# A graph layer and a routed expert layer: side work moved by one to eight steps, a larger scratch for indirect DMAs

### What does this kernel compute?

```python
def gnn(x, adj, W_rel, b_rel, W_root, g, b):
    h = layer_norm(x, g, b)
    conv = (adj @ h) @ W_rel + b_rel + h @ W_root
    return x + relu(conv)

def ffn(x, Wg, bg, W1, b1, W2, b2):                 # E=8, H=512, K=2
    topk_scores, topk_idx = top_k(x @ Wg.T + bg, 2)
    p = softmax(topk_scores)
    combine = sum(p[..., None] * one_hot(topk_idx, 8), axis=-2)
    return sum(combine[..., e:e+1] * (relu(x @ W1[e].T + b1[e]) @ W2[e].T + b2[e]) for e in range(8))

x = x + gnn(_layernorm(x), adj, ...)
x = x + ffn(_layernorm(x), ...)
```

### Which lines change?

The tables of steps get other numbers: quads 6 to 15 start one step later, quad 9 two; the statistics of groups 2, 3 and 4 move by 1, 1 and 8 steps, the ranking by 2, 1 and 1; the pace of the scatters and of two gathers moves by 1 to 3, and quads 0 and 1 are combined at steps 31 and 33 and no longer at 33 and 36. GpSimd waits at its end for all gathers. The scratch in which the descriptors of indirect DMAs are kept goes from 8192 to the default size.

```diff
-START = {6: 4, 7: 6, 8: 8, 9: 9, 10: 13, 11: 15, 12: 17, 13: 20, 14: 31, 15: 34}
+START = {6: 5, 7: 7, 8: 9, 9: 11, 10: 14, 11: 16, 12: 18, 13: 21, 14: 32, 15: 35}
 
 FINISH = {n: START[n | 1] + 5 + n % 2 for n in START}
-STATS = {2: 0, 3: 8, 4: 21}
-ROUTE = {2: 15, 3: 26, 4: 40}
-
-PACE_S = {1: 1, 2: 18, 3: 29, 4: 49}
-PACE_G = {0: 12, 1: 39, 2: 53, 3: 72}
-COMBINE = {0: 33, 1: 36, 2: 54, 3: 56, 4: 59, 5: 61, 6: 75, 7: 77, 8: 79, 9: 81}
+STATS = {2: 1, 3: 9, 4: 29}
+ROUTE = {2: 17, 3: 27, 4: 41}
+
+PACE_S = {1: 1, 2: 21, 3: 31, 4: 50}
+PACE_G = {0: 12, 1: 40, 2: 54, 3: 72}
+COMBINE = {0: 31, 1: 33, 2: 54, 3: 56, 4: 59, 5: 61, 6: 75, 7: 77, 8: 79, 9: 81}
@@ gpsimd
             gather(4)
+            for n in range(NQ):
+                pool.wait_ge(gathered[n], 2 * GT * 16)
@@ kernel
-    nc = bacc.Bacc("TRN2", target_bir_lowering=False, num_devices=1, dynamic_dma_scratch_size=8192)
+    nc = bacc.Bacc("TRN2", target_bir_lowering=False, num_devices=1)
```

### What did one profiled run look like?

How to read it: one execution, slowest core, us unless ns; L and a number is a source line. 1 busy time by engine, 2 the same in 40 slices (tenths; PEclk the granted TensorE clock), 3 DMA queues, 4 the chain that set the end, 5 groups by cost and what they waited for, 6 DMA issues and landing times.

```text
span 449.0 us, 12153 instructions
## 1 busy us (share of the span) xinstructions
PE 360.0 (80%) x3927; PEld 316.1 (70%) x3927; DVE 298.0 (66%) x1023; ACT 241.6 (54%) x519; POOL 252.1 (56%) x263
## 2 busy tenths in 40 slices
PE   2879785689988897778989989898999999998000
PEld 2778274569887897777769978776999877986000
DVE  4987897975758389796867667942687433766522
ACT  1885982257757975756447656443555434542000
POOL 3000670077731740777447777777777770677773
PEclk9997955799989999999999989999999999999655
DMA  8992177143139442332463755466589763534522
GB/s 259 370 389 91 42 238 189 26 118 89 55 92 163 100 95 64 100 96 70 108 120 95 130 143 133 105 142 132 142 143 178 186 128 91 111 103 123 187 88 64
DMA packets 86539, 59.47 MB, mean 132 GB/s; under 512 B 57426, under 2 KB 78546, under 8 KB 85844
## 3 DMA queue, kind: packets, MB, share of 16 engines
q1 hardware_dynamic: 78292, 41.92, 37.0%
q0 software_dynamic: 8192, 16.79, 13.9%
HBM read 19.61 MB, written 28.38 MB: 107 GB/s over the span
## 4 chain that ended last, share of the span: by engine, by line
PE 47%; DVE 23%; POOL 9%; issue 9%; ACT 7%; DMA 3%; POOLq 0%; DVEq 0%; SPq 0%; ACTq 0%
PE PH L1033 7%; POOL YG L366 7%; PE PY L1057 7%; PE PY L1062 6%; PE PY L1058 6%; PE PH L1035 5%; PE PH L1034 5%; DVE HL L608 4%; PE PB L950 3%; POOL rows L351 2%; ACT N L784 2%; PE PY L1049 2%; DVE STI L418 2%; ACT X L777 2%; ACT N L766 2%
## 5 line engine op out<-in xcount | busy, mean ns | idle before, releaser
L351 POOL DMA_INDIRECT rows<-XHL,IDX x128 | 125.9, 984 | 124.0 <-DVE IDX L580 85.8
L366 POOL DMA_INDIRECT YG<-yrows,IDX x128 | 121.9, 952 | 66.0 <-issue 48.8
L608 DVE SCALAR_TENSOR_TENSOR HL<-PH,HH 128x512 f16<-128x512 f32 (+1 forms) x168 | 108.1, 672 | 75.2 <-ACT HH L841 72.9
L841 ACT ACTIVATE HH<-PH 128x512 f16<-128x512 f32 (+1 forms) x168 | 95.9, 581 | 53.1 <-PE PH L1035 49.8
L1033 PE MATMUL PH<-XT,W1H 128*128 128x256 f16 (+1 forms) x396 | 103.6, 263 | 14.1 <-issue 7.2
L1058 PE MATMUL PY<-W2H,HL 128*128 x652 | 114.9, 220 | 0.0
L1057 PE MATMUL PY<-W2H,HH 128*128 x652 | 114.7, 220 | 0.0
L1034 PE MATMUL PH<-XT,W1H 128*128 128x256 f16 (+1 forms) x396 | 102.5, 260 | 0.0
L1035 PE MATMUL PH<-XT,W1L 128*128 128x256 f16 (+1 forms) x396 | 102.3, 260 | 0.0
L1062 PE MATMUL PY<-W2L,HH 128*128 x652 | 100.3, 220 | 0.0
L849 ACT ACTIVATE YB<-PY 128x256 f32<-128x256 f32 x84 | 31.6, 377 | 90.0 <-PE PY L1062 87.9
(11 more groups left out here) (192 smaller groups left out, 488.2 us busy)
## 6 DMA issues: line engine op xcount, KB each, us to landing
yrows<-YB SPq DMA_DIRECT2D x37, 256.0 KB
rows<-XT SPq DMA_DIRECT2D x2, 2496.0 KB, 12.5
YG<-in_w SPq DMA_DIRECT2D x2, 2048.0 KB, 11.9
out<-X SPq DMA_DIRECT2D x16, 256.0 KB
X<-in_x SPq DMA_DIRECT2D x3, 1024.0 KB, 5.4
ADJ<-in_adj SPq DMA_DIRECT2D x32, 64.0 KB, 2.8
rows<-XHL,IDX POOLq DMA_INDIRECT x128, 2.3
YG<-yrows,IDX POOLq DMA_INDIRECT x128, 2.6
```

Of the source, the lines that this page charges most:

```text
L351: nc.gpsimd.indirect_dma_start(rows[g % 2], bass.IndirectOffsetOnAxis(ap=IDX[:, col:col + 1], axis=0), XHL[:, src:src + 2 * P].bitcast(F32 ...
L366: nc.gpsimd.indirect_dma_start(YG[g % 2][:, dst:dst + P], None, yrows[g], bass.IndirectOffsetOnAxis(ap=IDX[:, col:col + 1], axis=0)).then_ ...
L608: nc.vector.scalar_tensor_tensor(layer(HL[:, at:at + 2 * BW], p), layer(PH[p % 2 * 2 + h][:, :], p), 0.0, layer(HH[:, at:at + 2 * BW], p), ...
L841: nc.scalar.activation(layer(HH[:, at:at + 2 * BW], p), layer(PH[p % 2 * 2 + h][:, :], p), ACT.Relu).then_inc((hia_made, hib_made)[h], 1)
```

### What were the times without the change?

| | us |
|---|---|
| median of 3 runs | 450.9 |
| lowest, highest | 450.03, 452.92 |
| the profiled execution, its own time | 450.9 |
| its span in the profile | 449.0 |
| PE busy | 360.0 (80%) |
| DVE busy | 298.0 (66%) |
| POOL busy | 252.1 (56%) |
| ACT busy | 241.6 (54%) |

### What was predicted before the run?

TensorE was taken to set the pace to step 72, GpSimd's gathers behind it. From 450.9 us, 3.5 (quad 9) and 1 (statistics) came off and 2 (late scatter) went on: 448.4 us, range 442.5 to 453.5.

### Faster or slower?

Run time went up by 1.2%.

The kernel after the change takes 456.04 us (median; 455.80 to 457.34) against 451.53 us (450.03 to 452.92) of the kernel before, a ratio of 1.0121 with a 95% interval of 1.0083 to 1.0161: slower by 5.5 us (3.7 to 7.3). The medians, of four executions each, lie 4.5 us apart; the interval of the ratio holds that too. Its profiled execution took 455.86 us, with a span of 454.1 us against 449.0 before. The two spans differ by 5.1 us, and the question is where they lie.

A forecast was written before the change was run, and what follows sets the result against it.

The forecast's parts named there:

- an end that the change does not touch: From 382.70 us, 48 gathers at an even 1.25 us, then last landing, combine and store: 60 us claimed untouched.
- the larger scratch changes nothing: At the final gathers: the even 1.25 us was taken as making descriptors, not waiting for room; no change in time.
- end before VectorE has combined: At GpSimd's end: the waits added behind the last gather end before VectorE has combined it; no time added.
- quad 9's wait and its slow clock: At 120 to 130 us: transpose's 1.8 us wait for quad 8's residual and 1.7 us of slow clock go, together 3.5 us.
- the statistics of group 4: They leave step 21, ahead of 200 to 210 us; 1 us saved of 11.5 us that outputs wait for VectorE's HL.
- the late scatter of group 2: Scatter paced to y_made 29; four more issues, a landing and a load leave hidden(32) waiting some 2 us.
- The relief of step 21: Group 4's statistics leave step 21, where TensorE is then busy 6.41 of 10 at 200 to 210 us; 1 us saved.
- The waits for ScalarE in `xn_transpose`: In xn_transpose: these waits, 6.8 us, stay, as finish follows start by the same steps.
- the late scatter and VectorE's crowding at steps 27 to 32: Strongest way to slower: late scatter and VectorE's crowding each stall TensorE 4 us, with a clock drop behind: 456 us.

### Why was the prediction wrong?

The forecast was 448.4 us, from steps that reach step 72 some 2.5 us earlier and an end that the change does not touch. The kernel became 5.5 us slower (1.0121, 1.0083 to 1.0161).

**The main cause: GpSimd's drain at the end of the program grew from 4.6 to 9.2 us, because the scratch for the descriptors of indirect DMAs grew.** Every engine waits for it there: their closing semaphores stand at 454.0 us, right behind its end at 453.8. With the larger scratch alone in the kernel before the time rose by 3.1 us (1.6 to 4.6), as the drain then ended 9.3 us behind the last gather and 3.1 us behind SyncE; with the new waits as well it rose by 3.8 us (2.6 to 5.0) and the span by 5.6 us, with none of the new tables of steps. In the trace of the whole change the drain grew by 4.6 us and started 1.9 us later, and it had been 1.5 us ahead of SyncE: 5.0 us, where the spans differ by 5.1.

**The step that failed: "the larger scratch changes nothing".** It was taken from the even 1.25 us of the gathers, which shows that the scratch doesn't limit their rate. That part held: with a scratch of 4096 and of 24576 (and the waits, in the kernel before) the gathers run at 1.25 and 1.26 us. But from this I concluded that it costs nothing anywhere. The drain stood in the rows of line 84, in the kernel before already as by far the longest of them, 19.6 us from 427.7, and I never asked what it did behind the last gather. By the Trainium skill (DMA: Bandwidth & Descriptors, section SWDGE vs HWDGE vs iDMA) GpSimd writes the descriptors of its DMAs into rings that lie in a part of SBUF set aside for them. A drain that gets longer with that part fits this; what it does with the rings no run here shows.

**The waits at GpSimd's end, which were to "end before VectorE has combined".** The end of the waits was forecast rightly. They let GpSimd go at 444.5 us, where VectorE combines from 444.4 to 446.7. But they were judged against VectorE only, and not against the drain that stands behind them. With the waits alone the kernel took 0.3 us more (-0.9 to +1.5), as a drain of 4.64 us from 444.7 ends only 0.3 us behind SyncE. With the large scratch there is no such room, and the 1.9 us by which the waits delay the drain go into the end in full, by the trace.

**The steps: 3.5 us off for quad 9's wait and its slow clock, 1 us off for the statistics of group 4, 2 us on for the late scatter of group 2.** With the new tables alone the time changed by -0.2 us (-1.8 to +1.4), where -2.5 was forecast. The named waits moved the way that was forecast; what the sum lacked is a second wait for rows, at step 12, and slow clocks in other places. The figures below are of one trace of each kernel, those of the new tables alone where it is said:

- Quad 9's wait did fall, from 1.8 us to 0.5 in two waits, and its stretch kept the full clock. The copy of step 9's output stands at 130.94 us before and at 123.32 after, 7.6 us earlier. Of this lead 2.9 us stood at step 8 already (120.74 and 117.89), so step 9 gave 4.8 us, and part of that is side work that is only put off to later steps:

```profile
130.94 0.38 ACT L849 ACTIVATE YB<-PY 128x256 f32<-128x256 f32 x1 [0.86 <-PE PY L1062]
```

```profile
123.32 0.38 ACT L851 ACTIVATE YB<-PY 128x256 f32<-128x256 f32 x1 [0.86 <-PE PY L1064]
```

- More than half of it went at once: at step 11 the lead was down to 2.9 us. Ahead of step 12, the first of group 1, TensorE ran into that group's scatter, 32 issues of GpSimd of which the last starts at 125.76 us, and waited 3.1 us for the transposed rows (3.0 with the tables alone, none before). The forecast had no term for it. Two of TensorE's waits of the kernel after (us, times, longest), the first in the stretch 126 to 138 us, the second in 178 to 206 us:

```profile
PE PH L1035 <- DMA XT<-rows: 3.1, 1, 3.1
```

```profile
PE PC L967 <- ACT N L786: 3.9, 1, 3.9
```

- The slow clock did not go away, it moved and grew (over the span 0.921 before, 0.916 after). Busy time by stretch (PE, PEld, DVE, ACT, POOL), granted clock, DMA share, GB/s; after, to be held against 0.83 at 120 to 130 us and 1.00 at 200 to 210 us in the kernel before:

```profile
120.00:130.00 10.00, 7.97 (x103) 7.34 (x101) 8.21 (x38) 6.93 (x18) 5.19 (x6) 1.00 0.20 56
130.00:140.00 10.00, 8.58 (x69) 8.02 (x70) 5.97 (x28) 6.90 (x16) 0.00 (x0) 0.83 1.02 191
...
180.00:190.00 10.00, 6.06 (x45) 5.64 (x42) 8.81 (x32) 5.99 (x15) 0.24 (x1) 0.66 0.30 53
190.00:200.00 10.00, 10.00 (x88) 9.11 (x89) 4.22 (x13) 6.49 (x15) 6.29 (x7) 0.83 0.23 68
200.00:210.00 10.00, 8.77 (x113) 7.64 (x111) 8.93 (x34) 5.08 (x11) 7.21 (x8) 1.00 0.34 93
```

- The kernel before has these rows at 180 to 200 us:

```profile
180.00:190.00 10.00, 7.97 (x94) 7.57 (x95) 8.00 (x24) 8.11 (x19) 7.56 (x9) 1.00 0.38 103
190.00:200.00 10.00, 9.50 (x108) 8.62 (x107) 8.52 (x39) 6.37 (x14) 7.71 (x8) 1.00 0.41 102
```

  TensorE waits for ScalarE's norm there in both (3.6 us before, 3.9 after), but after the change its clock falls to half for part of it, and the row 190 to 200 is full at 0.83 with 88 matmuls where 108 stood. The two rows hold 0.34 x 10 + 0.17 x 10 = 5.1 us of clock not granted. Some 0.8 us of that falls into the idle time itself, which ends at 184.65 us (clock 0.78 at 182 to 184 us, 0.50 behind it), so about 4.3 us were lost at work, an estimate from these rows. The copies of the outputs show the loss: 4.7 us ahead at step 19 (184.14 before, 179.44 after), 3.8 us behind at step 22 (198.05, 201.87). Part of that swing is side work that was put off to these steps.
- The relief of step 21 did come, and more than the 1 us forecast: the stretch 200 to 210 us went from 6.41 to 8.77 us busy, and all waits of outputs for VectorE's HL from 11.5 to 7.9 us.
- The waits for ScalarE in `xn_transpose` stayed, as forecast: 6.8 us before, 6.3 after.
- The wait at step 32 for the late scatter, forecast as 2 us, came: 2.7 us with the tables alone, 2.6 after, none before. After the change the profile puts it down to VectorE's HL (timeline of SyncE and TensorE: the load of the rows, then the first matmul of `hidden(32)`):

```profile
234.73 1.23 SPq L249 DMA_TRANSPOSE XT<-rows  x1
...
237.91 0.39 PE L1035 MATMUL PH<-XT,W1H 128*128 128x256 f16 x1 [2.57 <-DVE HL L610]
```

  But `hidden(32)` asks only for the HL of steps up to 30, which ended at 232.4 us; the HL named is that of step 31 (237.41). TensorE starts 3.2 us behind the issue of the load of the rows, and with the tables alone, where the profile names the rows, 3.3 us behind it. So it waited for the rows here too. The copy of step 31 then stands 3.6 us later than before (238.62, 242.18), where that of step 30 was 0.5 us late; from step 52 on it is a steady 1.9. The y store of step 71 is issued at 377.82 us before and at 379.76 after.
- Of the 1.9 us that step 71 is late, the end saw nothing: the gathers start 4.9 us behind the issue of that store before and 3.0 us behind it after. Why it was quicker stays open; in the trace of the tables alone it was 3.4 us, in those with the old tables 4.4 to 4.9.

**What held:** GpSimd's 48 gathers at 1.25 us behind the issue of step 71's store were untouched. The chance of 0.18 for slower by over 1% was set on the steps; the named way to that side, 456 us from the late scatter and VectorE's crowding at steps 27 to 32, met the number by luck, as the cause was another.

### What carries over to other kernels?

Read the last 10 us of a trace engine by engine, the drains and closing semaphores too: a kernel ends when its last drain does, and a drain that hides 1.5 us ahead of SyncE is one setting away from setting the end. A buffer whose size doesn't limit the rate can still cost at the end, so a change of its size has to be priced at both places. And a lead won early in a pipeline is worth only as much as the next engine's schedule leaves of it: ask what the faster stretch runs into, here a scatter of 32 issues and a fallen clock. And where the profile names an engine for a wait, hold the name against what the program asks for at that place.

### What did the runs show of the hardware?

- The drain at the end of GpSimd's program, taken up after all its gathers had landed, took 2.03, 4.64, 9.21 and 10.52 us as the scratch for descriptors was set to 4096, 8192, the default and 24576. Without waits it starts long before (427.7 us) and ends 4.7 or 9.3 us behind the last gather's end, at 8192 and at the default, which is its length of 4.64 or 9.21 us again: by these figures its own time begins only when the gathers are done.
- The waits in front of the drain delay it by what lies between the end of the last gather and its landing, 1.9 us. With a scratch of 8192, where the drain was 1.5 us ahead of SyncE, the kernel took only 0.3 us more (-0.9 to +1.5).
- TensorE's granted clock of 0.66 at 180 to 190 us and 0.83 at 190 to 200 us came with a wait of 3.9 us, where in the kernel before a wait of 3.6 us at 178 to 182 us left it at 1.00. But the same kernel's row of 0.83 at 120 to 130 us came with a wait of only 1.8 us. The length of a wait alone does not tell whether the clock falls.
